# Edge messages of a small graph network on eight cores: smaller pieces of edge weights, fewer wide tiles, other places for the node products

### What is the reference?

```python
innode = jnp.broadcast_to(x[:, None, :, :], (x.shape[0], n, n, x.shape[-1]))
outnode = jnp.broadcast_to(x[:, :, None, :], (x.shape[0], n, n, x.shape[-1]))
e_in = jnp.concatenate([innode, outnode], axis=-1)
node2edge = jax.nn.relu(e_in @ W_e1 + b_e1)
edge2edge = jax.nn.relu(node2edge @ W_e2 + b_e2)
out = jnp.einsum('bij,bijh->bjh', adj, edge2edge)
out = jax.nn.relu(out @ W_n1 + b_n1)
out = jax.nn.relu(out @ W_n2 + b_n2)
out = jnp.concatenate([x, out], axis=-1) @ W_out + b_out
# result: _layernorm(x + out, axis=-1), eps 1e-5; everything float32
```

### What does the change do?

- Edge weights: 12 buffers of two tiles in place of 6 of four, so again 24 tiles are held. After the first 8 tiles all pieces are of two tiles; each is fetched when the two tiles that lay in its buffer are finished. The packs for the node layers and the natural adjacency are fetched behind later tiles than before.
- Wide tiles: graphs 2, 4, 6 and 7 have six (tile 1 is narrow there), the others seven, so 52 in all where there were 56. `prod` has 4 slots in place of 3.
- ReLU of y: ScalarE is 3 pairs ahead of the pair whose wide tile it sums, in place of 2.
- Node products are issued after tiles 4, 9 and 13 in place of 4, 7 and 10; the sum of squares and the normalization move back in the same way, and the normalization of graph 6 moves behind the last tile.
- The last graph has a PSUM place of its own: its node products use `act_bank`, its output product and root the free z slot. Its x part of the output product is issued ahead of the node layers.
- The last half tile is multiplied in two parts; the last two columns go to the next z slot. The last graph's wide sums go to PSUM and are saved from there, as for the others.
- The direct form on GpSimd, which was not in use, is taken out. ScalarE issues the transfer of `edge_pack` after its square root.

```diff
-P_RING = 3
-A_RING = 6
-CHUNK = 4
+P_RING = 4
+A_RING = 12
+CHUNK = 2
 FIRST_TILES = 8
-WIDE = (1, 3, 5, 7, 9, 11, 13)
-LAST_WIDE = (1, 3, 5, 7, 9, 11, 13)
-DIRECT = ()
+WIDE = ((1, 3, 5, 7, 9, 11, 13), (1, 3, 5, 7, 9, 11, 13), (3, 5, 7, 9, 11, 13), (1, 3, 5, 7, 9, 11, 13),
+        (3, 5, 7, 9, 11, 13), (1, 3, 5, 7, 9, 11, 13), (3, 5, 7, 9, 11, 13), (3, 5, 7, 9, 11, 13))
 FIRST_Y = 3
+LATE = 2
+RELU_LEAD = (2, 3, 5)
 WARM_UP = 4
 DMA = 16
 LN_EPS = 1e-5
 PARTS = ((1, 5), (5, 8))
 PE_EARLY = (6, 9, 16, 18, 24)
 ACT_EARLY = ((0, 3), (0, 4), (1, 0), (1, 1), (1, 5))
-PE_NODE = (4, 7, 10)
-ACT_BIAS, ACT_PREP, ACT_NODE, ACT_ROOT = (0, 6), (1, 2), (2, 4), 5
-DVE_NORM = (26, 27, 28, 29, 30)
+PE_NODE = (4, 9, 13)
+ACT_BIAS, ACT_PREP, ACT_NODE, ACT_ROOT = (0, 6), (1, 2), (2, 4), 6
+DVE_NORM = (29, 30, 30, 31, 31)
...
-        node_ps = node_bank[:, 0:2 * N]
-        dev_ps = node_bank[:, 2 * N:2 * N + 2 * F]
-        std2 = node_bank[:, 2 * N + 2 * F:2 * N + 2 * F + 2]
...
         def wide(tile):
-            return tile % TILES in (LAST_WIDE if tile // TILES == B - 1 else WIDE)
-
-        def direct(pair):
-
-            return pair > 2 and pair % PAIRS in DIRECT
-
-        def relus(pair):
-
-            return sum(not direct(n) for n in range(1, pair + 1))
+            return tile % TILES in WIDE[tile // TILES]
+
+        def relu_lead(pair):
+
+            return min(RELU_LEAD[pair] if pair < len(RELU_LEAD) else pair + 3, PAIRS * B - 1)
+
+        def z_of(tile):
+            return z_ps[:, tile % Z_RING]
+
+        def rows(a):
+            return a.rearrange("p j i -> p (j i)")
+
+        def node_ps(g):
+
+            return (act_bank if g == LAST else node_bank)[:, 0:2 * N]
+
+        def dev_ps(g):
+            if g == LAST:
+                return z_of(ALL)[:, HALF, 0:2 * F]
+            return node_bank[:, 2 * N:2 * N + 2 * F]
+
+        def std2(g):
+            if g == LAST:
+                return z_of(ALL)[:, HALF + 1, 0:2]
+            return node_bank[:, 2 * N + 2 * F:2 * N + 2 * F + 2]
...
-            def first_half(k):
-                t = FIRST_TILES + 2 * k
-                src = adj_t[t // TILES, t % TILES * TJ:(t % TILES + 2) * TJ, :].rearrange("j i -> (j i)")
-                dst = adj_wide[:, t // CHUNK, t % CHUNK:t % CHUNK + 2].rearrange("p t j i -> p (t j i)")
-                sp.dma_start(dst, src.partition_broadcast(H)).then_inc(half_in[k], DMA)
-
             def adj_chunk(c):
-                sp.wait_ge(z_free, freed((c - A_RING) * CHUNK + CHUNK - 1, 1))
+                if c >= A_RING:
+                    sp.wait_ge(z_free, freed((c - A_RING) * CHUNK + CHUNK - 1, 1))
                 b, q = divmod(c, TILES // CHUNK)
                 src = adj_t[b, q * CHUNK * TJ:(q + 1) * CHUNK * TJ, :].rearrange("j i -> (j i)")
...
-            for k in range(len(half_in)):
-                first_half(k)
-                if k == 1:
+            for c in range(FIRST_TILES // CHUNK, CHUNKS):
+                adj_chunk(c)
+                if c == 8:
                     sp.dma_start(node_sb[:], node_pack).then_inc(node_pack_in, DMA)
                     sp.dma_start(out_sb[:], out_pack).then_inc(out_pack_in, DMA)
-                if k == 3:
+                if c == 14:
                     sp.dma_start(adj_nat[:], adj_n).then_inc(adj_nat_in, DMA)
-            for c in range(A_RING, CHUNKS):
-                adj_chunk(c)
-                if c == 19:
+                if c == 40:
                     store(0)
-                if c == 27:
+                if c == 56:
...
-                if direct(pair):
-                    for n in range(2 * TJ):
-                        ins = nc.gpsimd.tensor_scalar(y[:, n, :], v_of(b), u_of(b)[:, at + n:at + n + 1], 0.0,
-                                                      ALU.add, ALU.max)
-                    ins.then_inc(y_sum, 1)
-                else:
-                    each_v = v_of(b).unsqueeze(1).broadcast_to(shape)
-                    each_u = u_of(b)[:, at + lo:at + 2 * TJ].unsqueeze(2).broadcast_to(shape)
-                    nc.gpsimd.tensor_tensor(y, each_v, each_u, ALU.add).then_inc(y_sum, 1)
+                each_v = v_of(b).unsqueeze(1).broadcast_to(shape)
+                each_u = u_of(b)[:, at + lo:at + 2 * TJ].unsqueeze(2).broadcast_to(shape)
+                nc.gpsimd.tensor_tensor(y, each_v, each_u, ALU.add).then_inc(y_sum, 1)
...
-            act.dma_start(edge_sb[:], edge_pack).then_inc(edge_pack_in, DMA)
             act.wait_ge(root_in_set, 1)
             nc.scalar.activation(root_in[:], root_in[:], ACT.Sqrt)
+            act.dma_start(edge_sb[:], edge_pack).then_inc(edge_pack_in, DMA)
...
-                    if b == B - 1:
-                        to = agg[:, b, t * TJ + n:t * TJ + n + 1]
-                    else:
-                        to = wide_sums[:, b % 2, t * TJ + n:t * TJ + n + 1]
+                    to = wide_sums[:, b % 2, t * TJ + n:t * TJ + n + 1]
                     ins = nc.scalar.activation(p, p, ACT.Copy, accum_out=to)
...
-                    if pair + 2 < PAIRS * B and not direct(pair + 2):
-                        relu_y(pair + 2)
+                    for n in range(relu_lead(pair - 1) + 1 if pair else FIRST_Y // 2 + 1, relu_lead(pair) + 1):
+                        relu_y(n)
                     if b and p == 0:
                         save_wide(b - 1)
                     if b in ends and p in ACT_NODE:
                     for tile in (2 * pair, 2 * pair + 1):
                         if wide(tile):
                             sum_wide(tile)
+            save_wide(B - 1)
             node_relu(LAST, 0)
             node_relu(LAST, 1)
             root(LAST)
...
-                elif c < A_RING:
-                    if tile % 2 == 0:
-                        dve.wait_ge(half_in[(tile - FIRST_TILES) // 2], DMA)
                 elif tile % CHUNK == 0:
-                    dve.wait_ge(adj_in[c % A_RING], DMA * (c // A_RING))
+                    dve.wait_ge(adj_in[c % A_RING], DMA * (c // A_RING + (c % A_RING >= FIRST_TILES // CHUNK)))
...
             def narrow_half(tile, half):
                 b, t = divmod(tile, TILES)
-                dve.wait_ge(z_ready, 2 * tile + half + 1)
                 for n in range(half * HALF, (half + 1) * HALF):
+                    if n % HALF == 0:
+                        dve.wait_ge(z_ready, 2 * tile + half + 1)
+                    if tile == ALL - 1 and n == TJ - LATE:
+                        dve.wait_ge(z_ready, 2 * ALL + 1)
                     j = t * TJ + n
-                    e = z_ps[:, tile % Z_RING, n, :]
+                    e = z_of(tile)[:, n, :] if n < TJ - LATE or tile < ALL - 1 else z_of(ALL)[:, n - TJ + LATE, :]
                     ins = nc.vector.scalar_tensor_tensor(
...
-                            if b in ends and at == 2 * t + half:
+                            if b in ends and ends[b] < LAST - 1 and at == 2 * t + half:
                                 norm(ends[b], step)
-            for step in range(NORM):
-                norm(LAST, step)
+            for g in (LAST - 1, LAST):
+                for step in range(NORM):
+                    norm(g, step)
...
-                y = y_ring[:, pair % Y_RING, at:at + HALF, :].rearrange("p j i -> p (j i)")
-                z = z_ps[:, tile % Z_RING, half * HALF:(half + 1) * HALF, :].rearrange("p j i -> p (j i)")
-                nc.tensor.matmul(z, w_e2, y, start=True, stop=True).then_inc(z_ready, 1)
+                y = y_ring[:, pair % Y_RING, at:at + HALF, :]
+                z = z_of(tile)[:, half * HALF:(half + 1) * HALF, :]
+                if tile < ALL - 1 or half == 0:
+                    nc.tensor.matmul(rows(z), w_e2, rows(y), start=True, stop=True).then_inc(z_ready, 1)
+                else:
+                    early = HALF - LATE
+                    nc.tensor.matmul(rows(z[:, 0:early]), w_e2, rows(y[:, 0:early]), start=True, stop=True
+                                     ).then_inc(z_ready, 1)
+                    pe.wait_ge(z_free, freed(ALL - Z_RING, 0))
+                    nc.tensor.matmul(rows(z_of(ALL)[:, 0:LATE]), w_e2, rows(y[:, early:]), start=True, stop=True
+                                     ).then_inc(z_ready, 1)
+
+            def out_x_product(g, k, b):
+                nc.tensor.matmul(dev_ps(g)[:, k * F:(k + 1) * F], x_sb[:, b, :], w_out_x, start=True, stop=False)
...
+                    elif g < LAST:
+                        pe.wait_ge(norm_step, NORM * g)
                     else:
-                        pe.wait_ge(norm_step, NORM * g)
-                    nc.tensor.matmul(node_ps[:, 0:cols], b_rows[:], flat(adj_nat[:, first:first + size]), start=True,
+                        pe.wait_ge(z_free, freed(ALL - Z_RING, 1))
+                        for k, b in enumerate(GROUPS[g]):
+                            out_x_product(g, k, b)
+                        pe.wait_ge(wide_saved, B)
```

(48 more changed lines are left out.)

### What does the profiler show before the change?

The page is one execution under the profiler, slowest core; times in us unless marked ns, Lnnn a source line. Parts: engine busy times, 40 slices in busy tenths (PEclk is TensorE's granted clock), DMA queues, the critical chain, the costliest instruction groups (busy, mean ns, idle before and its releaser), DMA issues.

```text
span 275.0 us, 3800 instructions; the slowest of 8 cores (266.1 to 275.0 us)
## 1 busy us (share of the span) xinstructions
PE 251.5 (91%) x592; PEld 109.7 (40%) x592; DVE 234.6 (85%) x1254; ACT 248.5 (90%) x1028; POOL 224.5 (82%) x68
## 2 busy tenths in 40 slices
PE   4999999979999699999999989999999989986963
PEld 2444443323344344433344444433344444432422
DVE  2798878959999649999998969999998969998491
ACT  4999997998989969699999999799999999799941
POOL 2999899999999748999998969999998969960000
PEclk9999999999999969999999999999999999999795
DMA  8999999999999999999999958588958740000000
GB/s 178 290 355 298 305 332 287 329 305 293 352 305 309 335 331 329 341 360 353 340 325 343 317 205 306 224 309 318 340 214 293 265 193 3 8 1 0 2 6 5
DMA packets 7843, 68.77 MB, mean 250 GB/s; under 512 B 1863, under 2 KB 2249, under 8 KB 3466
## 3 DMA queue, kind: packets, MB, share of 16 engines
q1 hardware_dynamic: 7674, 68.46, 74.8%
q10 hardware_dynamic: 144, 0.07, 0.1%
HBM read 68.26 MB, written 0.26 MB: 249 GB/s over the span
## 4 chain that ended last, share of the span: by engine, by line
ACT 46%; DVE 20%; DMA 17%; PE 16%; issue 1%
ACT prod L296 23%; ACT y_ring L285 21%; DMA adj_wide<-adj_t 16%; DVE z_ps L410 14%; PE z_ps L504 12%; DVE prod L419 5%; ACT node L327 1%; PE node_bank L535 1%; DMA first_pack<-pack 1%; PE node_bank L536 1%; PE z_ps L542 1%; DVE y_out L447 1%; DVE std L436 0%; PE node_bank L527 0%; PE act_bank L470 0%
## 5 line engine op out<-in xcount | busy, mean ns | idle before, releaser
L504 PE MATMUL z_ps<-y_ring,edge_sb 128*128 128x512 f32 x512 | 235.6, 611 | 5.3 <-ACT y_ring L285 4.4
L254 POOL TENSOR_TENSOR y_ring<-v,u 128x2048 f32<-128x2048 f32 x56 | 200.7, 3609 | 15.7 <-PE z_ps L504 14.2
L410 DVE SCALAR_TENSOR_TENSOR z_ps<-z_ps,neg_b_e,adj_wide 128x128 f32<-128x128 f32 x576 | 161.9, 352 | 9.8 <-DMA adj_wide<-adj_t 6.7
L504 PEld LDWEIGHTS z_ps<-y_ring,edge_sb 128*128 128x128 f32 x512 | 96.7, 194 | 134.4 <-issue 95.2
L296 ACT ACTIVATE prod<-prod 128x128 f32<-128x128 f32 x448 | 130.2, 507 | 14.9 <-DVE prod L419 14.9
L285 ACT ACTIVATE y_ring<-y_ring 128x2048 f32<-128x2048 f32 (+1 forms) x63 | 131.5, 2129 | 0.0
L296 ACT ACTIVATION_READ_ACCUMULATOR prod<-prod 128x1 f32 x448 | 110.7, 373 | 0.0
L419 DVE SCALAR_TENSOR_TENSOR prod<-z_ps,neg_b_e,adj_wide 128x1024 f32<-128x1024 f32 x56 | 71.7, 1280 | 19.7 <-PE z_ps L504 19.0
L410 DVE DVE_READ_ACCUMULATOR z_ps<-z_ps,neg_b_e,adj_wide 128x1 f32 x576 | 80.4, 140 | 0.0
L254 POOL TENSOR_TENSOR y_ring<-first_vu 128x2048 f32<-128x2048 f32 (+1 forms) x7 | 23.3, 3366 | 4.9 <-ACT first_vu L345 4.9
L535 PE MATMUL node_bank<-out_sb,x_sb 65*128 65x64 f32 x16 | 3.8, 326 | 7.3 <-ACT node L327 7.3
(11 more groups left out here) (42 smaller groups left out, 39.9 us busy)
## 6 DMA issues: line engine op xcount, KB each, us to landing
adj_wide<-adj_t SPq DMA_DIRECT2D x26, 2048.0 KB, 18.5
adj_wide<-adj_t SPq DMA_DIRECT2D x8, 1024.0 KB, 27.3
adj_wide<-adj_first SPq DMA_DIRECT2D x8, 512.0 KB, 10.7
adj_nat<-adj_n SPq DMA_DIRECT2D x1, 512.0 KB, 28.7
x_sb<-x_ones SPq DMA_DIRECT2D x1, 260.0 KB
out<-y_out SPq DMA_DIRECT2D x3, 64.0 KB, 9.5
node_sb<-node_pack SPq DMA_DIRECT2D x1, 161.0 KB, 21.1
first_pack<-pack SPq DMA_DIRECT2D x1, 97.5 KB
```

The costliest lines, as they stand in the source:

```text
L254: nc.gpsimd.tensor_tensor(y, each_v, each_u, ALU.add).then_inc(y_sum, 1)
L410: ins = nc.vector.scalar_tensor_tensor(out=e, in0=e, scalar=neg_b_e2[:], in1=adj_of(tile)[:, n, :], op0=ALU.max, op1=ALU.mult, accum_out=a ...
L504: nc.tensor.matmul(z, w_e2, y, start=True, stop=True).then_inc(z_ready, 1)
```

### How fast was the old version?

| | |
|---|---|
| time, median of 2 runs | 274.06 us (273.35 to 274.76) |
| profiled execution | 276.86 us, span of its slowest core 275.0 us |
| spans of the 8 cores | 266.1 to 275.0 us |
| granted TensorE clock, mean of each core | 0.970 to 0.989 of full |
| bytes moved by DMA | 68.77 MB, mean 250 GB/s |

### Faster or slower?

Run time went down by 2.7%.

The kernel after takes 268.65 us (median of 11 runs), beside 276.05 us for the kernel before (median of 10 runs on the same chips). Both medians count executions in which one die ran at a lower clock throughout; the ratios leave those out and are what to compare. The ratio is 0.9732, 95% interval 0.9676 to 0.9789: 2.7% faster. The profiled execution took 266.06 us, the span of its slowest core is 264.3 us. The spans of the cores now lie between 260.6 and 264.3 us, where they lay between 266.1 and 275.0 us.

What follows compares the result with a forecast made beforehand. The prediction took ScalarE to set the pace mid-kernel, at 3.87 us a pair. Savings of 5 us (wide tiles), 2 (node products), 1 (edge weights) and 1 (end) gave 274 - 9 = 265 us, range 258 to 271.

Steps and rivals of the forecast that it cites:

- ScalarE sets the pace, and four wide tiles fewer are worth 5 us.: Middle of the kernel: four wide tiles made narrow take 8.3 us from ScalarE, add 4.5 to VectorE; 5 us counted.
- The waiting around the node products is worth 2 us.: Node products: TensorE stands 7.3 us for the node ReLU, VectorE 19.0 us for z; 2 us counted as saved.
- a help to the node ReLU: Node products after tiles 9 and 13, ReLU three pairs ahead: node ReLU done before needed, within the 2 us term.
- The edge weights in pieces of two are worth 1 us.: VectorE's 6.7 us of waits for edge weights: fetches start and land earlier, but DMA engines are full; 1 us counted.
- The end is worth 1 us.: Kernel's end: early x product (0.43 us), no norm of graph 6 between the tiles, split last half; 1 us.

### Why the forecast time was right and its reasons only in part

The forecast was 265 us, 258 to 271; the kernel came out 2.7% faster, which is 266.7 us of 274.06. The sign and the size hold. The sum behind them doesn't: its largest term was wrong, its second far too small, and a loss of about 4 us wasn't in it. That these errors nearly cancelled is luck.

**The main cause.** The node layers' output product stood after tile 10 of the next graph, and its input, ScalarE's node ReLU, came later than that. On the slowest core TensorE stood 2.23, 1.09, 1.10 and 2.40 us at this place, and 0.46 us more at the end of the kernel, 7.3 us in all. With it stood everything behind it in TensorE's order, the z of the next tiles, so that VectorE waited 19.0 us for z. Putting the products after tiles 4, 9 and 13, with root and normalization moved to match, and nothing else, gave 0.9657 of the time of before (0.9543 to 0.9771), 9.4 us of 274.06. It cut these two waits to 0.5 and 4.2 us. Putting the old places back into the kernel after made it 5.0% slower.

Where the 9.4 us come from is seen when the cores are taken apart. Each row is one core in one profiled execution; which core is the slowest changes from one execution to the next:

| us | to graph 2 | graph 2 to 4 | graph 4 to 7 | graph 7 to end | span |
|---|---|---|---|---|---|
| before, core 0, the slowest | 80.6 | 66.0 | 92.6 | 35.9 | 275.0 |
| before, core 5 | 78.2 | 61.6 | 92.6 | 34.5 | 266.9 |
| pieces of two tiles alone, core 0 | 78.0 | 61.5 | 92.6 | 34.5 | 266.6 |
| node places alone, core 0 | 77.5 | 60.3 | 90.7 | 32.3 | 260.9 |
| node places alone, core 5 | 77.5 | 60.4 | 90.8 | 32.2 | 260.9 |

Core 5 kept the full clock up to 258 us in the kernel before. It gained 6.0 us with the node places alone, and TensorE's wait for the node ReLU on it fell from 6.2 to 0.5 us: about one for one. The rest of the 9.4 us is a second loss that only some cores had, mostly from graph 2 to 4 (66.0 beside 61.6 us), and that went as well.

**"ScalarE sets the pace, and four wide tiles fewer are worth 5 us."** This was the largest term, and it failed. The chain of waits did show ScalarE's 1.80 us for a ReLU and 2.07 us for a wide tile's sum, pair after pair. But with the wide tiles alone changed, the kernel got 0.9% slower (1.0046 to 1.0126), and ScalarE's wait for VectorE's products rose from 14.9 to 20.6 us while its work fell by 8.7 us. In the kernel after, going back to seven wide tiles cost 0.4%, within the uncertainty. On cores that kept the full clock and stood no more than 1.1 us at the node product, the stretch from graph 2 to graph 4 took 61.5 us before and 61.5 us with the wide tiles alone changed; 60.3 us with the node places alone (seven wide tiles still), 59.3 us with all but the fewer wide tiles, and 58.9 us with all. So the relief gave nothing while the node product held TensorE up, and little after that. A chain that names an engine for 46% of the span doesn't say that the engine had no idle time elsewhere; ScalarE had 14.9 us of waiting for VectorE, which in turn waited for TensorE.

**"The waiting around the node products is worth 2 us."** Right mechanism, wrong size: 9.4 us alone. The 7.3 us stood in the profile's list of waits, and the prediction had read them. It counted 2 of them, where a core at full clock got back nearly all. It also missed that behind such a wait TensorE can run on at a lower clock, which makes a slow core slower still. And it took the ReLU three pairs ahead for a help to the node ReLU: with the old places put back and the rest of the change kept, this lead with it, the wait was 9.2 us in place of 7.3.

In the kernel before, on its slowest core, the lower clock is seen in graph 2 (counted from 0). Timeline of TensorE, then windows with the busy times of TensorE, its weight load, VectorE, ScalarE and GpSimd, and the granted clock as the last column but two:

```profile
87.07 5.31 PE L504 MATMUL z_ps<-y_ring,edge_sb 128*128 128x512 f32 x12
94.61 0.42 PE L535 MATMUL node_bank<-out_sb,x_sb 65*128 65x64 f32 x2 [2.23 <-ACT node L327]
...
96.11 16.30 PE L504 MATMUL z_ps<-y_ring,edge_sb 128*128 128x512 f32 x31
```

```profile
84.00:91.00 7.00, 7.00 (x19) 3.29 (x18) 6.81 (x35) 7.00 (x30) 7.00 (x3) 1.00 0.99 308
91.00:98.00 7.00, 4.77 (x15) 2.70 (x14) 3.21 (x17) 7.00 (x31) 3.35 (x1) 0.78 1.00 329
98.00:105.00 7.00, 7.00 (x14) 2.98 (x13) 4.37 (x20) 4.81 (x23) 4.27 (x2) 0.74 1.02 337
```

TensorE waits 2.23 us until 94.6 us. From 91 to 105 us the granted clock is 0.78 and 0.74 where it was 1.00, that is, part of the stretch ran at 1.2 in place of 2.4 GHz. VectorE works 3.21 and 4.37 of 7 us. With the node places alone changed, no slice but the last shows a clock under 0.9 on the slowest core. The Trainium skill, "TensorE: Matmul & The Clock Gate", section "What's actually happening", describes this as a gate that passes only part of the clock's pulses and is set by how busy the engine has been recently; the trace agrees, as the clock falls at the idle stretch and not ahead of it. The length of the wait alone doesn't decide it: in the same execution the clock was 0.83 from 90 to 100 us on core 3, with a wait of 1.92 us, and 1.00 all through on core 2, with waits of 1.95 us there and of 2.40 us at 248 us. What decides it isn't shown.

**"The edge weights in pieces of two are worth 1 us."** They are worth 3.7 us alone, 1.35% (0.53 to 2.17%). They shortened the slow cores only: the cores came to lie within 1.5 us, and the core that had taken 267.4 us took 267.2 us. The metric is the slowest core, so this counts in full. The prediction took the waits for edge weights as waits of VectorE and nothing more. In the kernel before, the six cores that waited 2.6 to 6.7 us for edge weights then stood 1.9 to 2.2 us at the node product of graph 2, and three of them lost the full clock there; the two that waited 1.0 and 1.2 us stood 1.1 us and kept it. With pieces of two alone all eight stood 1.1 us, kept the clock there, and took 61.5 or 61.6 us from graph 2 to 4. So this gain and that of the node places are in part the same one, and their sum, 13.1 us, is not to be expected; the two weren't run together.

Inside the kernel after nothing of it is seen, as pieces of four in their place took no longer (0.9698 beside 0.9732). The hold-up described below stops VectorE early on, while the fetches run on: with pieces of four and the hold-up there, no core waited more than 1.2 us for these pieces; with pieces of four and the hold-up removed, five cores waited 4.1 to 6.0 us again. So the hold-up hid the waits. What small pieces would save in a kernel without the hold-up wasn't parted from the earlier fetch of the packs and stays open.

**"The end is worth 1 us."** The chain from VectorE's last tile to the end took 4.7 to 5.3 us on the eight cores before and 4.0 to 4.5 us after, so some 0.7 us for the early product and the rest. The last graph as a whole gained 4.2 us on core 2. With the node places alone, from which the rework of the end was missing, 2.1 us of that were there. The rest belongs to several parts of the change that weren't parted.

**What the prediction didn't see.** The ReLU three pairs ahead was put down as a pure help. In most of the steady part it is one: TensorE waited 0.17 us in each pair for the ReLU before, eight matmuls in 3.70 us every 3.87 us, and after it runs 72 of them in 32.27 us without a gap. Timeline of TensorE, core 2, first before and then after:

```profile
116.11 3.70 PE L504 MATMUL z_ps<-y_ring,edge_sb 128*128 128x512 f32 x8 [0.17 <-ACT y_ring L285]
119.98 3.70 PE L504 MATMUL z_ps<-y_ring,edge_sb 128*128 128x512 f32 x8 [0.17 <-ACT y_ring L285]
```

```profile
109.31 32.27 PE L501 MATMUL z_ps<-y_ring,edge_sb 128*128 128x512 f32 x72 [0.41 <-DVE z_ps L408]
```

But ScalarE takes its work in program order, and the save of v for the later graphs stands behind the ReLU at pair 8. With the longer lead this is the ReLU of pair 11, whose sum GpSimd had not made yet, while TensorE stood in front of the product that needs v. Chain of waits of the kernel after on its slowest core:

```profile
40.53 7.14 POOL y_ring L254 x2
...
47.69 1.91 ACT y_ring L285
...
49.71 0.39 ACT v L280
...
50.14 1.65 PE node_bank L484 x2
51.79 11.68 PE z_ps L501 x24
```

TensorE stood 5.3 us there (0.9 to 4.2 us on the other cores, 0.3 us before) and came back at a lower clock (0.89 over 42 to 74 us). With the lead of three only from pair 10 on, the kernel took 262.6 us, 0.9580 of before (0.9545 to 0.9614); with a lead of two throughout it took 0.9655. So the change as made gave back about 1.6% (0.9580 / 0.9732 = 0.984), some 4 us. The node places alone would have given all that was measured.

The lead isn't the only cause of this hold-up. The change also fetches `out_pack` later, and GpSimd waits for it ahead of the sums that ScalarE needs. With the lead put off to pair 10, TensorE still stood 1.6 to 3.6 us on seven cores, and GpSimd waited 1.9 to 4.7 us for `out_pack` on them. With `out_pack` fetched early and the lead left in, TensorE stood 2.5 or 4.2 us on each core. With both put right it stood 0.3 us on all eight. (In the last two the edge weights came in pieces of four.)

### What carries over to other kernels?

Where an engine stands in front of a small product in its program order, don't count the wait alone: count what stands behind it, and read the granted clock after it. Here a core at full clock got back the whole wait, 6.0 us of time for 5.7 us less waiting, and the slowest core more: the kernel gained 9.4 us, where 2 had been counted. An engine on which the chain of waits lies need not be the limit while it also has idle time that another engine's delay causes, here 14.9 us; remove the delay first, and only then rebalance. Where the time is that of the slowest of several cores, compare the same stretch on a slow core and on a fast one: what only the slow one has is a cause of its own. And when work is issued further ahead on an in-order engine, go through the small operations that now stand behind it, and move them forward at the same time.

### What was not expected of the hardware?

The clock of TensorE fell at single waits of 1.9 to 2.4 us (2.23 us: 0.78 over 91 to 98 us in the kernel before; 2.35 us: 0.83 over 258 to 268 us in the kernel with the old places put back), with the engine at work again at once. Other waits of 1.95 and 2.40 us left it at 1.00, and so did all those of 1.1 us in the kernel before. And the eight cores, with the same program, differ by 8.9 us in the kernel before, where the waits for edge weights were 6.7 us on one core and 1.0 us on another; with pieces of two tiles alone the difference is 1.5 us.
